# Moving a feed-forward tail, a transposition and some projections later in the written order of a two-layer sandwich kernel

## The chip, the cores and the metric

The kernel runs on the 8 cores of one Trainium2 chip. Every core executes the same program on its own batch element (1024 tokens of 128 features), and the cores exchange nothing. The metric is the device time in microseconds (us) of the slowest core. The engines of a core are named as the profile names them: PE (matrix engine; PEld is its weight load), DVE (vector engine), ACT (scalar engine), POOL (GpSimd), SP (which here only issues DMA transfers). Each engine works through its own list of instructions in order.

## What is computed

Four residual blocks follow each other, `x = x + layernorm(block(layernorm(x)))`: a linear attention (LA), a feed-forward (FF0), a windowed attention (WA) and a second feed-forward (FF1). The windowed attention is where the change lies:

```python
qkv = x @ Wqkv.T + bqkv                   # 16 heads of 8 features
scores = q . k[n - offset] * scale + pos_bias   # 68 offsets, 0..64 and 96, 128, 192
scores = where(n - offset >= 0, scores, -inf)
out = softmax(scores) @ v[n - offset]
gate = sigmoid(x @ Wgate.T + bgate)
return flat(out) * gate @ Wout.T + bout
```

## The kernel before

The 1024 tokens are worked on in two halves, c = 0 and 1, of 512 tokens (four tiles of 128). After FF0's last matmuls a list of steps begins that `attention_order` (from L832) writes. Every step gets a number, its place in time, by a call `at(time, ...)`; the list is sorted by that number, and each engine then works through its own part of every step in this one order. So the numbers are no due times: they only say what stands ahead of what on each engine's list. The steps are:

- `cat c which g`: three 128x512 matmuls (L91 to L93) that project half c to keys or queries of head group g, then one ACT instruction (L1158) and one DVE instruction (L1192) that write `kcat` or `qcat`. `v c b` and `gate c` are the projections for values (24 or 6 short matmuls, copied to `vhalf` by L1206) and gate (three 128x512 matmuls and a sigmoid on ACT, L1163). All of half 1 need the transposed x of half 1.
- a turn n = 0 to 7 is a pair (half c, head group g), n = 4c + g. `part Q n` and `part K n` are four DMA issues each on SP that lay queries or keys out (`q_apart`, `k_apart`). `top n u` (u = 0 to 7) is a pair of matmuls (L1067) and a pair of reductions on DVE (L1221) that find the largest score. `negate n` (DVE, L1230 and L1233) negates the maxima into `negpair`. `place n` spreads them out on POOL (L1013, `spread`), and PE adds them up into the bank TR (L1076). `settle n` (DVE, L1241) adds this to `qcat`.
- a round r = 0 to 3 is two turns. `prob r u p` is two bias matmuls (L1092) and two or more score matmuls (L1099), and an exponential on ACT (L1171). `weigh` multiplies by the values (L1118).
- `tail FF0 1 k` ends FF0 for half 1. For this half much of it is POOL's (`POOL_TAILS`): with k = 0 DVE scales the sum (L315) and takes moments (L259 to L265), and POOL computes a root (L278), four normalizations (L370) and the addition to x (L377). With k = 2 DVE takes moments of the new x, and POOL computes a root and the normalized `xn`. With k = 1 and 3 nothing is issued. `turn WA 1` transposes that `xn` on PE (L383, four instructions), and ACT (L388) and DVE (L392) split it in two parts.

prob, cat, v and gate share a ring of three banks: each waits until the step three ahead of it in the ring has been read out. TR is shared by `place`, `turn WA 1`, `back` and others: each waits until the one ahead has been read out. A `place` on POOL also waits until PE is done with the place ahead, since `spread` is one buffer. `part Q n` waits on SP for its `cat` and, from n = 2 on, for the tops of turn n-2.

Of the kernel before, what the change touches and what calls it, by code (L numbers as in the profile page):

```python
# [52 lines left out]
LA, FF0, WA, FF1 = range(4)  # L53
# [46 lines left out]
def build(nc, a, out, table):  # L100
    with ExitStack() as ctx:
# [694 lines left out]
        QUERY, KEY = 0, 1  # L796
# [35 lines left out]
        def attention_order():  # L832

            timed = []

            def at(time, *step):
                timed.append((time, len(timed), step))
            for c, g, time in ((0, 2, -0.72), (0, 3, -0.5), (1, 0, 0.05), (1, 1, 0.3), (1, 2, 0.95), (1, 3, 1.2)):  # L840
                at(time, "cat", c, KEY, g)
                at(time + 0.1, "cat", c, QUERY, g)
            for c, time in ((0, -0.4), (1, 1.3)):
                for b in range(len(V_WINDOWS)):
                    at(time + 0.1 * b, "v", c, b)
            at(-0.35, "gate", 0)
            at(-0.02, "gate", 1)
            for k in range(TAIL):
                at((-0.6, -0.45, -0.3, -0.2)[k], "tail", FF0, 1, k)
            at(-0.1, "turn", WA, 1)  # L850
            for n in range(len(TURNS)):
                r, begin = n // 2, 0.44 * n - 1.02
                at(max(begin - 0.3, -1.1 + 0.01 * n), "part", QUERY, n)
                at(max(r - 0.96, -0.9) + 0.01 * n, "part", KEY, n)
                for u in range(QBANKS):
                    at(begin + 0.4 * u / QBANKS, "top", n, u)
                at(begin + 0.41, "negate", n)
                at(begin + 0.52 if n else -0.31, "place", n)
                at(begin + 0.6 if n else -0.22, "settle", n)
            for n in range(len(ROUNDS)):  # L860
                for k, (u, p) in enumerate((u, p) for u in range(U) for p in range(4)):
                    at(n + k / 16, "prob", n, u, p)
                for u in range(1, U, 2):
                    at(n + (4 * u + 6.5) / 16, "weigh", n, u)
                at(n + 1.25, "collect", n)
                at(n + 1.4, "back", n)
            at(2.5, "flat_turn", 0)
            at(2.6, "project_out", 0)
            for k in range(TAIL):
                at(2.7 + 0.15 * k, "tail", WA, 0, k)  # L870
            at(3.4, "turn", FF1, 0)
            timed.sort()
            return [step for _, _, step in timed]
# [16 lines left out]

        last = len(ROUNDS) - 1
        order += attention_order()
        assert order.pop() == ("back", last)
        order += feed_forward(1, {
# [566 lines left out]
```

## Time and profile before

| | |
|---|---|
| three runs | 355.68, 358.54, 359.31 us (median 358.54) |
| profiled execution, its own time | 358.57 us |
| its span (core 4, the slowest; the others 350.2 to 355.4) | 356.8 us |
| busy share of the span | PE 84%, PEld 67%, DVE 56%, ACT 44%, POOL 29% |
| chain that ended last, by engine | PE 54%, DVE 22%, POOL 10%, issue 6%, ACT 5%, DMA 2% |

The span is the time from the first to the last instruction of the slowest core; the run's own time is 1.77 us longer, which is what lies around the span. Times in rows are microseconds from the start of the span. In a row of the timeline the first two numbers are the start and the duration; a number in brackets is how long the engine was idle just before the row, and behind the arrow stands what ended that. Several instructions of a kind are merged into one row (x4). The attention's written order runs from about 162 to 294 us.

### The profile page before, as it was taken

To read this page: it belongs to the slowest core of one execution; us is meant where nothing else is said; L and a number is where in the kernel's file an instruction comes from. 1 tells how busy PE (TensorE), PEld (TensorE's weight loads), DVE (VectorE), ACT (ScalarE), POOL (GpSimd) and SP (SyncE) were. 2 spreads that over 40 slices of the span, in tenths; PEclk is the share of its full clock that TensorE was granted. 3 is DMA by queue.
4 is the path that set the end of the run, shared out by engine and by line. 5 is a ranking of instruction groups with operands and counts; after the bars stand their busy time and mean duration, and the time that the engine had idled before them with its cause. 6 is when DMAs were issued, how large, how long until landed. Compare 5 with 4: busy or idle time off the path is not lost.

```text
span 356.8 us, 5257 instructions; the slowest of 8 cores (350.2 to 356.8 us)
## 1 busy us (share of the span) xinstructions
PE 298.3 (84%) x1928; PEld 240.5 (67%) x1928; DVE 198.1 (56%) x665; ACT 156.3 (44%) x248; POOL 104.4 (29%) x99
## 2 busy tenths in 40 slices
PE   0699999987499699697694989999879898979991
PEld 0399877687377477485683877878758766757781
DVE  0820102479777737866845668787641106483865
ACT  2254344600157458442310754533325538645860
POOL 1377300222315102740436022412227200430331
PEclk9999999999579789988655899999989999989997
DMA  6799900000000000004304012731840000000001
GB/s 173 179 229 275 172 13 3 0 2 0 2 0 0 1 2 0 0 0 92 57 2 88 0 32 53 137 58 35 181 118 2 2 0 2 0 0 2 0 29 31
DMA packets 40178, 17.58 MB, mean 49 GB/s; under 512 B 28788, under 2 KB 37080, under 8 KB 40152
## 3 DMA queue, kind: packets, MB, share of 16 engines
q1 hardware_dynamic: 35656, 10.08, 14.1%
q0 software_dynamic: 4208, 6.51, 8.1%
q10 hardware_dynamic: 288, 0.65, 0.7%
q8 instruction: 15, 0.25, 0.3%
q14 instruction: 11, 0.09, 0.1%
HBM read 12.09 MB, written 0.55 MB: 35 GB/s over the span
## 4 chain that ended last, share of the span: by engine, by line
PE 54%; DVE 22%; POOL 10%; issue 6%; ACT 5%; DMA 2%; POOLq 0%; DVEq 0%
PE ps L1092 6%; PE ps L435 4%; PE ps L1118 4%; PE ps L91 4%; PE ps L92 3%; PE ps L1099 3%; PE ps L93 3%; POOL rstd L278 3%; DVE z L352 3%; DVE ps L1221 3%; POOL hid_lo L791 3%; DVE stats L259 3%; PE ps L1067 3%; PE ps L696 2%; PE ps L695 2%
## 5 line engine op out<-in xcount | busy, mean ns | idle before, releaser
L1171 ACT ACTIVATE prob<-ps 128x512 f32<-128x512 f32 (+2 forms) x64 | 35.7, 560 | 44.0 <-PE ps L1099 42.6
L695 PE MATMUL ps<-hid_hi,h 128*128 128x512 f32 x128 | 53.7, 419 | 1.4 <-POOL hid_lo L791 1.4
L278 POOL TENSOR_TENSOR rstd<-rstd,minus_half 128x4 f32<-128x4 f32 x18 | 18.7, 1038 | 117.0 <-DVE rstd L265 117.0
L696 PE MATMUL ps<-hid_lo,h 128*128 128x512 f32 x128 | 52.3, 409 | 0.0
L1221 DVE CUSTOM_DVE_ANT_0 ps<-ps,bias_q 128x224 f32<-128x224 f32 (+6 forms) x128 | 43.6, 397 | 11.7 <-PE ps L1067 11.4
L383 PE MATMUL ps<-ident,xn 128*128 128x128 f32 x32 | 8.9, 407 | 28.3 <-DVE xn L284 23.7
L1067 PE MATMUL ps<-kcat,q_apart 128*128 128x224 f32 (+6 forms) x128 | 28.0, 320 | 5.2 <-DMA q_apart<-qcat 3.0
L695 PEld LDWEIGHTS ps<-hid_hi,h 128*128 128x128 f32 x128 | 25.3, 197 | 9.9 <-POOL hid_lo L791 3.1
L757 ACT ACTIVATE hid_hi<-ps,ff_scale 128x512 fp32r<-128x512 f32 x32 | 22.3, 696 | 21.4 <-PE ps L696 21.4
L791 POOL TENSOR_TENSOR hid_lo<-gelu,hid_hi 128x512 fp32r<-128x512 f32 x16 | 20.2, 1293 | 38.6 <-ACT gelu L761 38.6
L1099 PEld LDWEIGHTS ps<-qcat,k_apart 128*128 128x128 f32 x152 | 26.9, 193 | 5.2
L1067 PEld LDWEIGHTS ps<-kcat,q_apart 128*128 128x128 f32 x128 | 23.5, 225 | 8.9 <-DMA q_apart<-qcat 5.5
L696 PEld LDWEIGHTS ps<-hid_lo,h 128*128 128x128 f32 x128 | 25.2, 197 | 5.4
L388 ACT CAST xt_hi<-ps 128x512 fp32r<-128x512 f32 x8 | 4.7, 585 | 51.7 <-PE ps L383 51.7
L1013 POOL TENSOR_TENSOR spread<-negpair,own_query 128x1024 fp32r<-128x1024 f32 x8 | 15.3, 1910 | 39.6 <-DVE negpair L1233 39.6
L1092 PE MATMUL ps<-bias_k_hi,turned 128*128 128x512 f32 (+1 forms) x64 | 26.7, 417 | 0.0
L1099 PE MATMUL ps<-qcat,k_apart 128*128 128x256 f32 (+3 forms) x152 | 26.7, 271 | 0.0
L383 PEld LDWEIGHTS ps<-ident,xn 128*128 128x128 f32 x32 | 5.1, 175 | 31.8 <-issue 14.3
L772 DVE SCALAR_TENSOR_TENSOR full<-ps,ff_scale,gated 128x512 f32<-128x512 f32 x16 | 12.0, 751 | 25.0 <-ACT gated L746 24.5
L1092 PE MATMUL ps<-bias_k_lo,turned 128*128 128x512 f32 (+1 forms) x64 | 24.8, 388 | 0.0
L761 ACT ACTIVATE gelu<-ps,ff_scale 128x512 f32<-128x512 f32 x32 | 22.3, 696 | 0.5 <-POOL hid_lo L791 0.5
L352 DVE TENSOR_SCALAR z<-z,mean_var,rstd 128x128 f32<-128x128 f32 x16 | 16.2, 1073 | 8.1 <-POOL rstd L278 8.1
(161 smaller groups left out, 677.3 us busy)
## 6 DMA issues: line engine op xcount, KB each, us to landing
h<-in_L_h1t POOLq DMA_DIRECT2D x2, 1024.0 KB, 11.8
h<-in_L_h2t POOLq DMA_DIRECT2D x2, 1024.0 KB, 13.2
q_apart<-qcat SPq DMA_DIRECT2D x32, 64.0 KB, 2.2
k_apart<-kcat SPq DMA_DIRECT2D x16, 88.0 KB, 2.8
bias_k_lo_raw<-bias_by_distance SPq DMA_DIRECT2D x2, 512.0 KB, 17.3
k_apart<-kcat SPq DMA_DIRECT2D x16, 64.0 KB, 2.1
wk_raw<-in_L_WK ACTq DMA_DIRECT2D x1, 512.0 KB, 5.6
x<-in_x SPq DMA_DIRECT2D x2, 256.0 KB, 8.0
```

Source lines behind the costliest of these rows:

```text
L278: nc.gpsimd.tensor_tensor(rstd[:, cols], rstd[:, cols], minus_half[:, :], ALU.pow).then_inc(rstd_ready, 1)
L352: nc.vector.tensor_scalar(z[:, t, :], z[:, t, :], mean_var[:, t, 0:1], rstd[:, t:t + 1], ALU.subtract, ALU.mult).then_inc(dve_own.sem, dve ...
L695: pe.matmul(ps[:, bank, :], w[:, k, o * P:(o + 1) * P], hid_hi[i][src][:, k, :], start=(k == 0), stop=False)
L696: return pe.matmul(ps[:, bank, :], w[:, k, o * P:(o + 1) * P], hid_lo[i][src][:, k, :], start=False, stop=(k == NB - 1))
L757: nc.scalar.activation(hid_hi[i][layer % 2][:, o, :], ps[:, bank, :], ACT.Gelu, scale=scale[:, 1 + layer, o:o + 1]).then_inc(s.gelu_hi, 1)
L761: nc.scalar.activation(gelu[i][:, n % 2, :], ps[:, bank, :], ACT.Gelu, scale=scale[:, 1 + layer, o:o + 1]).then_inc(s.gelu_full, 1)
L791: nc.gpsimd.tensor_tensor(hid_lo[i][1][:, o, :], gelu[i][:, n % 2, :], f32(hid_hi[i][1][:, o, :]), ALU.subtract).then_inc(s.gelu_lo, 1)
L1067: mm = pe.matmul(ps[:, k % 3, s * QWIN:s * QWIN + cols], q_apart[n % 2][:, 2 * u + s, :], kcat[:, g, lo:lo + cols], start=True, stop=True)
L1092: pe.matmul(both, turned[:, :], bias[:, pair:pair + 1, 0:wide].broadcast_to([P, 2, wide]), start=(k == 0), stop=False, skip_group_check=True)
L1099: mm = pe.matmul(o[:, part], k_apart[n % 4][:, p % 2, j - base // KB, :], qcat[:, TURNS[n][1], c * CH + queries.start:c * CH + queries.sto ...
L1171: nc.scalar.activation(prob[:, k % SLOTS, cols], ps[:, ring_bank(step), cols], ACT.Exp).then_inc(prob_ready, 1)
L1221: nc.vector.tensor_tensor_reduce(out=o, in0=o, in1=backwards(bias_q[:, g, 0:cols]), scale=1.0, scalar=-FAR, op0=ALU.add, op1=ALU.max, accu ...
```

## The change

Only numbers in `attention_order` change, so the same instructions are issued, in another order:

```diff
-for c, g, time in ((0, 2, -0.72), (0, 3, -0.5), (1, 0, 0.05), (1, 1, 0.3), (1, 2, 0.95), (1, 3, 1.2)):
+for c, g, time in ((0, 2, -0.5), (0, 3, 0.0), (1, 0, 0.46), (1, 1, 0.66), (1, 2, 1.0), (1, 3, 1.2)):
     at(time, "cat", c, KEY, g)
-    at(time + 0.1, "cat", c, QUERY, g)
+    at(time + 0.08, "cat", c, QUERY, g)
...
-at(-0.02, "gate", 1)
+at(0.85, "gate", 1)
 for k in range(TAIL):
-    at((-0.6, -0.45, -0.3, -0.2)[k], "tail", FF0, 1, k)
+    at((-0.55, -0.02, 0.1, 0.2)[k], "tail", FF0, 1, k)
-at(-0.1, "turn", WA, 1)
+at(0.31, "turn", WA, 1)
 for n in range(len(TURNS)):
     r, begin = n // 2, 0.44 * n - 1.02
-    at(max(begin - 0.3, -1.1 + 0.01 * n), "part", QUERY, n)
+    at(max(begin - 0.3, -1.1 + 0.01 * n, 0.56 if n == 4 else -2), "part", QUERY, n)
...
-    at(begin + 0.52 if n else -0.31, "place", n)
-    at(begin + 0.6 if n else -0.22, "settle", n)
+    at(begin + 0.52, "place", n)
+    at(begin + 0.6, "settle", n)
```

Round 0 has the numbers 0 to 1 here. The second tail, the transposition, `gate 1` and the projections of half 1 go from numbers around 0 to numbers inside the round, the key and query projections of half 0's groups 2 and 3 go later, and `place 0` goes from -0.31 to -0.50. On SP the order of the rows stays the same.

PE where turn 1 begins, before: the first rows are `top 1 4`, then `gate 0`, `top 1 5`, `place 0` (L1076) and the start of `v 0 1`.

```order
L1067 MATMUL ps<-kcat,q_apart_50 128x224 x2
L91 MATMUL ps<-xt_hi,wvg_hi 128x512
L92 MATMUL ps<-xt_lo,wvg_hi 128x512
L93 MATMUL ps<-xt_hi,wvg_lo 128x512
L1067 MATMUL ps<-kcat,q_apart_50 128x224 x2
L1076 MATMUL ps<-spread,row_of 128x512 x2
L91 MATMUL ps<-wvg_hi,xt_hi 128x128
```

PE at the same place in the change: `top 1 0` and `top 1 1` (the rows 128x32 to 128x128), `cat 0 K 2`, `place 0`, `top 1 2`, `top 1 3`, and the start of `cat 0 Q 2`.

```order
L1067 MATMUL ps<-kcat,q_apart_50 128x32
L1067 MATMUL ps<-kcat,q_apart_50 128x64
L1067 MATMUL ps<-kcat,q_apart_50 128x96
L1067 MATMUL ps<-kcat,q_apart_50 128x128
L91 MATMUL ps<-xt_hi,wqk_hi 128x512
L92 MATMUL ps<-xt_lo,wqk_hi 128x512
L93 MATMUL ps<-xt_hi,wqk_lo 128x512
L1076 MATMUL ps<-spread,row_of 128x512 x2
L1067 MATMUL ps<-kcat,q_apart_50 128x160
L1067 MATMUL ps<-kcat,q_apart_50 128x192
L1067 MATMUL ps<-kcat,q_apart_50 128x224 x2
L91 MATMUL ps<-xt_hi,wqk_hi 128x512
```

So `place 0` now stands behind two tops and one projection of turn 1's start, and ahead of `top 1 2` to `top 1 5`, `cat 0 Q 2`, `v 0 0` and `gate 0`, which it followed before.

DVE at the start of tail FF0 1 0 (L315 to L265), as a piece of the difference (- before, + the change); the rows 128x32 and 128x64 are `top 1 0`.

```order
+L1221 ISA ps,top<-ps,bias_q 128x32
+L1221 ISA top 128x1
+L1221 ISA ps,top<-ps,bias_q 128x64
+L1221 ISA top 128x1
 L315 TENSOR_TENSOR z<-ps,w_scale 128x512
 L259 BN_STATS stats<-z 128x6 x4
 L262 BN_AGGR mean_var<-stats 128x2 x4
 L265 TENSOR_SCALAR rstd<-mean_var 128x4
-L1221 ISA ps,top<-ps,bias_q 128x32
-L1221 ISA top 128x1
-L1221 ISA ps,top<-ps,bias_q 128x64
-L1221 ISA top 128x1
```

The tail's first part now stands behind `top 1 0` instead of ahead of it.

POOL, as a piece of the difference: the first two rows are the end of tail FF0 1 0, the spreads (L1013) are those of `place 0` onward, and L278 with the L370 row below it is tail FF0 1 2.

```order
 L370 TENSOR_SCALAR z<-z,mean_var,rstd 128x128 x4
 L377 TENSOR_TENSOR x<-x,z 128x512
-L1013 TENSOR_TENSOR spread<-negpair,own_query 128x1024
+L1013 TENSOR_TENSOR spread<-negpair,own_query 128x1024 x2
 L278 TENSOR_TENSOR rstd<-rstd,minus_half 128x4
 L370 TENSOR_SCALAR xn<-x,mean_var,rstd 128x128 x4
-L1013 TENSOR_TENSOR spread<-negpair,own_query 128x1024 x4
+L1013 TENSOR_TENSOR spread<-negpair,own_query 128x1024 x3
```

The first spread stays behind the tail's first part; the second spread moves ahead of its second part.

## Rows read from the trace of the kernel before

**Rows 1.** Busy time of each engine by stretch; columns stand in the first row

```profile
core 4: us, PE busy (x) PEld busy (x) DVE busy (x) ACT busy (x) POOL busy (x), PEclk, DMA share, GB/s
...
180.00:200.00 20.00, 14.74 (x53) 12.05 (x52) 9.68 (x50) 3.77 (x6) 7.97 (x8) 0.53 0.20 40
200.00:220.00 20.00, 18.80 (x135) 15.35 (x134) 14.77 (x71) 10.46 (x19) 3.83 (x2) 1.00 0.16 28
```

**Rows 2.** Timeline of PE, turn 1 and the transposition

```profile
172.24 1.11 PE L1067 MATMUL ps<-kcat,q_apart 128*128 128x32 f32 x4 [2.96 <-DMA q_apart<-qcat]
...
174.54 1.03 PE L1067 MATMUL ps<-kcat,q_apart 128*128 128x160 f32 x4
...
181.98 1.22 PE L1076 MATMUL ps<-spread,row_of 128*128 128x512 f32 x2 [0.43 <-POOL spread L1013]
...
186.94 0.57 PE L1067 MATMUL ps<-kcat,q_apart 128*128 128x32 f32 x2
190.31 0.45 PE L383 MATMUL ps<-ident,xn 128*128 128x128 f32 x1 [2.80 <-DVE qcat L1241]
```

**Rows 3.** Timeline of SP's queue, turn 1's query layout

```profile
168.11 21.16 SPq L971 DMA_DIRECT2D q_apart<-qcat  x12
```

**Rows 4.** Timeline of DVE, the end of negate 0 and the tail's start

```profile
171.65 0.17 DVE L1233 SCALAR_TENSOR_TENSOR negpair<-top,negpair 128x16 fp32r<-128x16 f32 x1
171.74 0.68 DVE L315 TENSOR_TENSOR z<-ps,w_scale 128x512 f32<-128x512 f32 x1
```

**Rows 5.** Timeline of POOL, the two parts of the tail

```profile
178.78 1.27 POOL L377 TENSOR_TENSOR x<-x,z 128x512 f32<-128x512 f32 x1 [0.50 <-POOL z L370]
180.01 1.91 POOL L1013 TENSOR_TENSOR spread<-negpair,own_query 128x1024 fp32r<-128x1024 f32 x1
188.24 1.03 POOL L278 TENSOR_TENSOR rstd<-rstd,minus_half 128x4 f32<-128x4 f32 x1 [6.31 <-DVE rstd L265]
189.37 3.14 POOL L370 TENSOR_SCALAR xn<-x,mean_var,rstd 128x128 f32<-128x128 f32 x4
```

**Rows 6.** Timeline of DVE, the end of turn 1, and a projection's last step

```profile
185.76 0.88 DVE L1206 TENSOR_TENSOR vhalf<-ps,bv_b 64x256 f32<-64x256 f32 x2 [3.37 <-PE ps L93]
...
188.19 0.40 DVE L1221 CUSTOM_DVE_ANT_0 ps<-ps,bias_q 128x224 f32<-128x224 f32 x1
...
189.55 0.68 DVE L1241 TENSOR_TENSOR qcat<-qcat,ps 128x512 fp32r<-128x512 f32 x1
190.15 0.21 DVE L1206 TENSOR_TENSOR vhalf<-ps,bv_b 64x64 f32<-64x64 f32 x1
...
190.47 0.17 DVE L1233 SCALAR_TENSOR_TENSOR negpair<-top,negpair 128x16 fp32r<-128x16 f32 x1
...
200.78 0.75 DVE L1192 SCALAR_TENSOR_TENSOR kcat<-ps,bqk,upper 128x512 fp32r<-128x512 f32 x1 [0.28 <-ACT upper L1158]
```

**Rows 7.** Timeline of PE, place 1 to the start of round 1

```profile
194.53 1.19 PE L1076 MATMUL ps<-spread,row_of 128*128 128x512 f32 x2 [1.17 <-DVE xt_lo L392]
...
197.23 0.63 PE L1092 MATMUL ps<-bias_k_hi,turned 128*128 128x512 f32 x1
...
198.91 0.44 PE L91 MATMUL ps<-xt_hi,wqk_hi 128*128 128x512 f32 x1
...
199.66 0.38 PE L1067 MATMUL ps<-kcat,q_apart 128*128 128x224 f32 x2
199.88 0.40 PE L1092 MATMUL ps<-bias_k_hi,turned 128*128 128x512 f32 x1
...
200.58 0.38 PE L1067 MATMUL ps<-kcat,q_apart 128*128 128x224 f32 x2
...
221.31 0.40 PE L1092 MATMUL ps<-bias_k_hi,turned 128*128 128x512 f32 x1
...
281.54 0.66 PE L383 MATMUL ps<-ident,xn 128*128 128x128 f32 x4 [0.91 <-DVE flat L1251]
```

**Rows 8.** Timeline of ACT, the last gate and the first exponential

```profile
198.18 1.28 ACT L1171 ACT_TABLE_LOAD   x1
199.47 0.60 ACT L1171 ACTIVATE prob<-ps 128x512 f32<-128x512 f32 x1
199.97 0.78 ACT L1158 ACTIVATE upper<-ps,bqk_low,low 128x512 fp32r<-128x512 f32 x1
```

## The prediction, as it was made before the result was known

> **What bounds the kernel now.** I read the stretches first, to see where the matrix engine (PE) is slow or idle, then the timelines of PE, DVE, POOL, ACT and SP in the stretch that the change touches, and last the order of the changed program beside it. From 200 us on PE is busy 18.80 of 20 us at full clock, but from 180 to 200 us only 14.74, at a granted clock of 0.53, which is nearly always the 1.2 GHz level [rows 1]. That stretch is the one that the change rewrites. PE waits there twice for something that the change touches: 0.43 us for the first spread, and 2.80 us ahead of the transposition [rows 2], then another 1.17 us ahead of place 1 [rows 7]. From round 0 on PE is nearly full, so a shift of PE's work at the start of round 1 (221.31 us, [rows 7]) goes through to the end: nothing behind it starts at a fixed time, and of the order behind it only two projections move by a step each.
>
> The whole question is therefore by how much PE arrives at the start of round 1 earlier or later. I follow PE through the new order.
>
> **1. Up to top 1 0: no change.** Turn 1 starts when its queries have landed. SP issues them from 168.11 us, behind turn 0's keys [rows 3], and PE starts at 172.24 us after 2.96 us of idleness [rows 2]. SP's order is the same, and the four projections that it waits for here are untouched. Moving `cat 0 K 2` and `cat 0 Q 2` behind this point only makes the wait longer. Still 172.24.
>
> **2. Place 0: a new wait of 8.7 us.** Before, tail FF0 1 0 starts on DVE at 171.74 [rows 4], and POOL ends it with the addition to x at 178.78 + 1.27 = 180.05 [rows 5]: 8.31 us. The spread for place 0 then takes 1.91 us [rows 5], and PE starts place 0 at 181.98 [rows 2]. The inputs of that spread were there at 171.65 + 0.17 = 171.82 [rows 4], so POOL kept it waiting for about 8 us behind the tail. In the change POOL still has the tail ahead of the spread, and DVE starts the tail only behind top 1 0. That is after 172.24 and before the four matmuls of tops 1 0 and 1 1 end at 173.35 [rows 2]; I take 173.0. So the tail ends at 173.0 + 8.3 = 181.3 and the spread at 183.2. PE has only two tops and one projection ahead of place 0; the same amount of work stood between 172.24 and 174.54 before [rows 2]. PE idles from 174.5 to 183.2, and everything behind it waits with it: top 1 2 to 1 7, `cat 0 Q 2`, values, gate. Before, that work filled these 8.7 us.
>
> **3. From place 0 to top 2 1: 13.1 us.** The deferred work is what ran from 174.54 to 186.94 + 0.57 = 187.51, less the 0.43 us wait, so 12.54 us [rows 2] with equal forms, at the low clock, plus one more top of 0.57 us (like 186.94, [rows 2]). I keep the low clock, since PE comes out of a longer wait than before. 183.2 + 13.1 = 196.3.
>
> **4. Place 1: 4.1 us later than before.** Its spread needs turn 1's maxima. Before, DVE began to copy `v 0 1` at 185.76 [rows 6], 1.75 us before PE had finished at 187.51. With one more top behind it that copy now begins at 196.3 - 0.57 - 1.75 = 194.0. Then come 0.88 us for the copy, and what ran from 188.19 to 190.47 + 0.17 = 190.64 without the 0.60 us of L1241 (189.55 to 190.15), which is now done earlier: 1.85 us [rows 6]. The tail's moments stand no longer in between. That gives 196.7, and 198.65 with the spread of 1.91 us. Before, the transposition with its wait and the split held place 1 until 194.53 [rows 7]. That wait is gone, and the new one ends 4.1 us later. From place 1 to the first probability it is 2.70 us as before (194.53 to 197.23, [rows 7]): place, a top and three 128x512 matmuls, now `cat 0 K 3` instead of the gate. Round 0 starts at 201.35 instead of 197.23. The clock rose 4.4 us after place 1 (at 198.91, where matmuls take 0.40 to 0.44 us, [rows 7]); I take the same here, so the part of the round at the low clock is equal.
>
> **5. Round 0 takes 7.1 us more than its 24.1 us** (197.23 to 221.31, [rows 7]):
> - Added work on PE: `cat 0 Q 3` and `gate 1` at 0.75 each (198.91 to 199.66) and four transpositions, 0.66: 2.16 us [rows 7].
> - Turn 3's queries: `cat 0 Q 3` now stands only three tops and three probabilities ahead of top 3 0. A probability takes 0.70, a top 0.22 [rows 7], the first ones about twice that at the low clock. The projection ends at 201.35 + 1.4 + 0.9 + 0.7 + 0.75 = 205.1. ACT's 0.78 [rows 8] and DVE's 0.75 [rows 6] make it 206.6, and SP's issues and the landing 4.13 (168.11 to 172.24, [rows 2, 3]): 210.75. PE has 3 x 0.92 = 2.76 us of work and is there at 207.85: a wait of 2.9. By bounds 2 to 4.
> - The transposition: behind `cat 0 Q 3` DVE takes the moments, which with the handover to POOL take 188.24 - (185.76 + 0.88) = 1.6 [rows 5, 6]; POOL needs 189.37 + 3.14 - 188.24 = 4.27 [rows 5]. So `xn` is complete at 206.6 + 1.6 + 4.27 = 212.5. PE arrives at 211.0 and could be done at 211.65: a wait of 1.0, by bounds 0 to 2.
> - `gate 1` among exponentials: ACT loads one table for the sigmoid and one to go back, 2 x 1.28 = 2.56, and the exponential follows 1.29 us after the load starts [rows 8]. Before there was one change of table for both gates. Three banks of the ring hide a part, so between 0 and 2.56; I take 1.0.
> - Round 0's present waits, at most 20 - 18.80 = 1.2 us [rows 1], I leave as they are.
>
> On the tables the Trainium skill (ScalarE: Activation LUTs, section What ACT_TABLE_LOAD costs) states more than the row: besides 1.283 us for the load some 1.38 us to drain, 2.66 us a change. By that the term of 1.0 would be about 2.1 and the sum below 12.3. The row shows the exponential right behind the load, and I stay with it.
>
> **Sum.** 4.1 + 2.16 + 2.9 + 1.0 + 1.0 = 11.2 us, added to the profiled execution's own 358.57, which is the runs' median of 358.54 within 0.03: **369.8 us**.
>
> **Rivals.**
> A. The clock is up early. If the work behind place 0 ran at 2.4 GHz, PE would need half of 13.1, and DVE would be the limit. Between place 0 and negate 1 DVE has six tops of 0.68 (two took 188.19 to 189.55), 0.60, 0.75, two copies of 0.88 and 0.5 for the rest, 7.7 us [rows 6], from about 184.4. The spread ends at 194.0, and 1.35 instead of 2.70 us later round 0 starts at 195.4, 1.8 us earlier than now. With 7.1 that is +5.3: 363.9. For it: the block begins with 3 us of long matmuls. Against it: the same mix ran at the low level before up to 198.9 [rows 2, 7], and PE now comes from 8.7 us of idleness.
> B. The clock falls again behind the wait for turn 3's queries. The two waits of 2.96 and 2.80 us were each followed by matmuls at the low level (place 0 and 1 last 1.22 and 1.19 us, [rows 2, 7]). If PE again needs 4.4 us to come back, it loses half of that: 372.0. Against it: the work ahead of this wait is denser than ahead of those two.
> The Trainium skill (TensorE: Matmul & The Clock Gate, section Loop structure matters more than you think) has it as a rule that a wait for a transfer between bursts of matmuls makes the next burst run cold. By it B's time would come; the two waits of this trace agree, but none of them stands inside a dense round.
> C. Not slower: the spread of place 0 does not stand behind the tail. If POOL did it at 171.82, or anyhow before about 174.5, PE would find it ready, be through with the block at 174.54 + 13.1 = 187.6, and reach place 1 2.35 us later at 190.0: 4.5 us earlier than now. Round 0's 7.1 would leave +2.6: 361.2, and a higher clock on that denser work would bring it to 358 or somewhat less. It decides where the spread starts: each us before 181.3 gives back one. Against it speak the 8 us that this spread waited behind the same tail [rows 4, 5], and the order of POOL's rows.
>
> **How the numbers follow.** Chances: forecast 0.54, B 0.17, A 0.16, C 0.13. About 1% (3.6 us) is what a measurement can tell from no change here. Forecast, A and B are all slower by more than that, 0.87; of C I count 0.09 within 1% and 0.04 faster. The predicted time is the forecast's. The range reaches from A's 363.9 down a little, to 363.5, and up over B with some of the upper bounds (4 for the queries, 2.56 for the tables) to 373.5; C and what lies above are left out.
>
> **What would show it.** In the changed profile PE should idle 8 to 9 us ahead of the first L1076, released by POOL's spread, with the spread starting near 181. Place 1 should start near 198.6, the transposition should stand inside round 0 behind a wait of about 3 us for `q_apart`, ACT should show four table loads where there were two between 175 and 235, and round 1 should start near 232.5. If the wait ahead of the first L1076 is under 3 us, step 2 is wrong, and with it the sign. If the matmuls between 184 and 196 take 0.4 us for 512 columns, A is right; if they take 0.63 behind the wait for turn 3, B is.

## The result, and the profile after

The change takes **369.92 us** (median of 4 runs, 368.38 to 370.81), the kernel before 358.76 beside it: a ratio of 1.0299, interval 1.0262 to 1.0335. The forecast was 369.8. The profiled execution took 368.38 us, with a span of 366.6 us on core 1, the slowest; the other cores lie between 364.5 and 366.5, so all eight became slower. Here and below, a run in which the cores of one die show a much lower granted clock than those of the other is left out of times and ratios (among the runs of the experiments one each of e4, e8 and e10).

The busy time by stretch of that core shows the loss around the rewritten order, beside [rows 1]:

```profile
core 1: us, PE busy (x) PEld busy (x) DVE busy (x) ACT busy (x) POOL busy (x), PEclk, DMA share, GB/s
160.00:180.00 20.00, 6.99 (x26) 4.51 (x24) 10.62 (x57) 2.10 (x3) 5.41 (x7) 0.61 0.24 47
180.00:200.00 20.00, 15.60 (x58) 14.12 (x59) 9.43 (x45) 2.75 (x3) 3.76 (x2) 0.50 0.08 14
200.00:220.00 20.00, 16.76 (x80) 14.19 (x80) 12.84 (x58) 10.25 (x15) 6.03 (x6) 0.78 0.20 40
220.00:240.00 20.00, 18.88 (x155) 14.65 (x154) 13.85 (x59) 12.73 (x21) 4.44 (x3) 1.00 0.39 74
```

PE is idle for 13 of the 20 us up to 180, is then at the low clock level for a whole stretch (0.50), and loses some 2 us of busy time and a fifth of the clock from 200 to 220, where it was at 1.00 before. From 220 us on it is about as full as in the last stretch of [rows 1]. PE's timeline of this core, with the rows that answer to [rows 2, 7] (top 1 0, place 0, place 1, the first probability of round 0, top 3 0, the transposition, the round's later matmuls, round 1):

```profile
170.72 1.11 PE L1067 MATMUL ps<-kcat,q_apart 128*128 128x32 f32 x4 [4.27 <-DMA q_apart<-qcat]
...
172.60 0.63 PE L93 MATMUL ps<-xt_hi,wqk_lo 128*128 128x512 f32 x1
181.91 1.22 PE L1076 MATMUL ps<-spread,row_of 128*128 128x512 f32 x2 [8.68 <-POOL spread L1013]
...
197.45 1.22 PE L1076 MATMUL ps<-spread,row_of 128*128 128x512 f32 x2 [2.41 <-POOL spread L1013]
...
200.18 0.63 PE L1092 MATMUL ps<-bias_k_hi,turned 128*128 128x512 f32 x1
...
205.85 0.40 PE L1092 MATMUL ps<-bias_k_lo,turned 128*128 128x512 f32 x1
209.42 0.64 PE L1067 MATMUL ps<-kcat,q_apart 128*128 128x32 f32 x2 [2.94 <-DMA q_apart<-qcat]
...
211.09 0.48 PE L383 MATMUL ps<-ident,xn 128*128 128x128 f32 x1 [0.30 <-POOL xn L370]
...
211.80 0.63 PE L1092 MATMUL ps<-bias_k_lo,turned 128*128 128x512 f32 x1
...
213.50 0.63 PE L1092 MATMUL ps<-bias_k_lo,turned 128*128 128x512 f32 x1
...
215.86 0.40 PE L1092 MATMUL ps<-bias_k_lo,turned 128*128 128x512 f32 x1
...
231.93 0.50 PE L1092 MATMUL ps<-bias_k_hi,turned 128*128 128x512 f32 x1
```

The 8.68 us stand ahead of place 0, released by POOL's spread, and so they do on every core (8.67 to 8.69). On this core the clock was low ahead of them already (0.63 us for 512 columns at 172.60), so the wait did not bring it down; it was low before and stayed low behind it. POOL's timeline says why PE waits, beside [rows 5]:

```profile
178.73 1.26 POOL L377 TENSOR_TENSOR x<-x,z 128x512 f32<-128x512 f32 x1 [0.51 <-POOL z L370]
179.94 1.91 POOL L1013 TENSOR_TENSOR spread<-negpair,own_query 128x1024 fp32r<-128x1024 f32 x1
195.49 1.91 POOL L1013 TENSOR_TENSOR spread<-negpair,own_query 128x1024 fp32r<-128x1024 f32 x1 [13.64 <-DVE negpair L1233]
```

The first spread again follows the tail's last row without a gap: POOL was busy with the tail, not waiting for maxima. The second one is released by DVE's negation.

ACT's timeline around gate 1, beside [rows 8]:

```profile
227.54 1.28 ACT L1163 ACT_TABLE_LOAD   x1
229.54 0.69 ACT L1163 ACTIVATE gate_t<-ps,bg 128x512 f32<-128x512 f32 x1 [0.72 <-PE ps L93]
230.25 1.28 ACT L1171 ACT_TABLE_LOAD   x1
231.54 0.55 ACT L1171 ACTIVATE prob<-ps 128x192 f32<-128x192 f32 x2
```

There are four table loads between 175 and 235 us, at 186.09, 201.21, 227.54 and 230.25. The first of the two rows' loads is done before PE has the gate's matmuls ready (0.72 us of waiting behind it). Behind the second the exponential starts 1.29 us after the load did.

### The profile page after: what moved, and what is told of

Same layout as the page of the kernel before. It is cut to its first block, busy times and chain, and to the rows that moved or that the text cites. A ratio compares the mean times of both kernels' runs of the same rounds, so it can differ in the third digit from the quotient of the medians.

```text
span 366.6 us, 5260 instructions; the slowest of 8 cores (364.5 to 366.6 us)
## 1 busy us (share of the span) xinstructions
PE 297.7 (81%) x1928; PEld 239.3 (65%) x1928; DVE 198.7 (54%) x665; ACT 158.6 (43%) x250; POOL 104.2 (28%) x99
## 4 chain that ended last, share of the span: by engine, by line
PE 51%; DVE 21%; POOL 10%; issue 6%; ACT 5%; SPq 3%; DMA 3%; POOLq 0%; ACTq 0%; DVEq 0%
PE ps L1092 6%; PE ps L91 4%; PE ps L435 4%; PE ps L1118 4%; PE ps L93 4%; PE ps L92 4%; PE ps L1099 3%; DVE z L352 3%; POOL rstd L278 3%; POOL hid_lo L791 3%; POOL spread L1013 3%; DVE stats L259 2%; PE ps L1067 2%; DVE ps L1221 2%; PE ps L695 2%
## 5 line engine op out<-in xcount | busy, mean ns | idle before, releaser
L278 POOL TENSOR_TENSOR rstd<-rstd,minus_half 128x4 f32<-128x4 f32 x18 | 18.6, 1036 | 118.0 <-DVE rstd L265 118.0
L1067 PE MATMUL ps<-kcat,q_apart 128*128 128x224 f32 (+6 forms) x128 | 28.9, 325 | 9.7 <-DMA q_apart<-qcat 7.5
L1067 PEld LDWEIGHTS ps<-kcat,q_apart 128*128 128x128 f32 x128 | 23.7, 228 | 14.4 <-DMA q_apart<-qcat 10.6
L757 ACT ACTIVATE hid_hi<-ps,ff_scale 128x512 fp32r<-128x512 f32 x32 | 22.2, 694 | 21.2 <-PE ps L696 21.2
L1158 ACT ACTIVATE upper<-ps,bqk_low,low 128x512 fp32r<-128x512 f32 x16 | 12.4, 778 | 41.1 <-PE ps L93 40.9
L1013 POOL TENSOR_TENSOR spread<-negpair,own_query 128x1024 fp32r<-128x1024 f32 x8 | 15.3, 1907 | 48.0 <-DVE negpair L1233 48.0
L383 PE MATMUL ps<-ident,xn 128*128 128x128 f32 x32 | 8.2, 390 | 24.1 <-DVE xn L284 22.9
```

What stands on the lines that cost most here:

```text
L278: nc.gpsimd.tensor_tensor(rstd[:, cols], rstd[:, cols], minus_half[:, :], ALU.pow).then_inc(rstd_ready, 1)
L757: nc.scalar.activation(hid_hi[i][layer % 2][:, o, :], ps[:, bank, :], ACT.Gelu, scale=scale[:, 1 + layer, o:o + 1]).then_inc(s.gelu_hi, 1)
L1013: nc.gpsimd.tensor_tensor(spread, negpair[:, n % 2, :, :, None].broadcast_to([P, 2, CH // QB, QB]), own_query[:, None, None, :].broadcast_ ...
L1067: mm = pe.matmul(ps[:, k % 3, s * QWIN:s * QWIN + cols], q_apart[n % 2][:, 2 * u + s, :], kcat[:, g, lo:lo + cols], start=True, stop=True)
```

## The experiments

Ratios are to the kernel before, run beside each; "the change" is 369.92.

**e1: the spread ahead of the tail.** One number of the change moves the tail's first part behind place 0, so that POOL's list has the spread first. On DVE the tail then stands behind top 1 1 and the last step of `cat 0 K 2` too.

```diff
-    at((-0.55, -0.02, 0.1, 0.2)[k], "tail", FF0, 1, k)
+    at((-0.49, -0.02, 0.1, 0.2)[k], "tail", FF0, 1, k)
```

> The changed kernel with one number different: tail FF0 1 0 at -0.49 instead of -0.55, so that the spread of place 0 stands ahead of the tail on POOL. Theory (step 2: the first spread waits behind the tail, and PE with it): PE's wait of 8.7 us ahead of the first L1076 is gone or under 1 us, round 0 keeps its 31 to 32 us, and the time is 360 to 363.5 us. Rival (the wait only stands where PE would lose the time anyway, and the loss is round 0's): the wait is gone but a wait of like length comes ahead of place 1, and the time stays at 367 to 370.

361.18 us (359.76 to 362.76), ratio 1.0057 (1.0034 to 1.0080): 8.7 us less than the change. PE's timeline of core 2, the slowest:

```profile
174.19 1.12 PE L1067 MATMUL ps<-kcat,q_apart 128*128 128x32 f32 x4 [4.30 <-DMA q_apart<-qcat]
...
176.49 1.05 PE L1076 MATMUL ps<-spread,row_of 128*128 128x512 f32 x2
...
179.21 0.28 PE L93 MATMUL ps<-wvg_hi,xt_lo 128*128 128x128 f32 x1
...
202.55 0.64 PE L1067 MATMUL ps<-kcat,q_apart 128*128 128x32 f32 x2 [3.01 <-DMA q_apart<-qcat]
```

Place 0 has no wait any more, 2.3 us after top 1 0, and turn 3's queries are waited for as in the change. The wait at place 0 is POOL's order, and by the medians a price as large as the wait reaches the end. The values' short matmuls behind place 0 run at the high level here (0.28 us).

**e2: place 0 back where it was**, in the change, and **e5: place 0 alone**, in the kernel before. The lines for `settle` go likewise (-0.22 for n = 0, and begin + 0.6).

Of e2:

```diff
-    at(begin + 0.52, "place", n)
+    at(begin + 0.52 if n else -0.31, "place", n)
```

Of e5:

```diff
-    at(begin + 0.52 if n else -0.31, "place", n)
+    at(begin + 0.52, "place", n)
```

> The changed kernel with place 0 and settle 0 back at the numbers of before (-0.31 and -0.22), POOL's order as in the change. Theory: PE does its tops, values and gate while the spread is made, waits some 2 us instead of 8.7 ahead of place 0, but round 0 keeps its 31 to 32 us: 363 to 366.5 us. Rival (all of the loss is place 0's wait): about the kernel before, 358 to 360. Rival (none of it): 369 to 370.

> The kernel before with place 0 and settle 0 at the change's -0.50 and -0.42, and nothing else. Theory (a spread asked for too early stalls PE by itself): PE waits 7 to 8 us ahead of the first L1076, the transposition's wait comes behind it and stays near 2.8, and the time is 4 to 7 us above before, 363 to 366. Rival (the early place costs nothing where the tail is as early as before, since the transposition's wait shrinks by as much): 358 to 360.

e2: 363.83 us, ratio 1.0136 (1.0098 to 1.0173). e5: 365.31 us, ratio 1.0163 (1.0130 to 1.0197). Both times lie in the theory's ranges: place 0 alone carries more than half of the loss, and undoing it gives 6.1 us back. In e2 3.3 to 4.3 us of waiting are left, not the 2 expected; the tail still starts later than before. In e5 PE's timeline (core 7) has the wait, and behind it the transposition waits for `xn` as it did before:

```profile
184.01 1.22 PE L1076 MATMUL ps<-spread,row_of 128*128 128x512 f32 x2 [8.61 <-POOL spread L1013]
...
196.45 0.45 PE L383 MATMUL ps<-ident,xn 128*128 128x128 f32 x1 [3.69 <-POOL xn L370]
```

The same core of the kernel before:

```profile
180.97 0.73 PE L1076 MATMUL ps<-spread,row_of 128*128 128x512 f32 x2 [2.94 <-POOL spread L1013]
```

That row shows what [rows 2] could not: the 0.43 us ahead of place 0, and the low clock there (1.22), are those of core 4. On the other seven cores of the kernel before PE waited 0.9 to 3.1 us there, and place 0 took 0.73 to 0.74. In e5 it waits 7.4 to 8.6 us, on average of the cores 5.7 more, and the kernel loses 5.9. The transposition's wait lies between 2.8 and 3.7 us in both.

**e3: turn 3's projections earlier**, in the change: `cat 0 K 3` and `cat 0 Q 3` go ahead of round 0.

```diff
-for c, g, time in ((0, 2, -0.5), (0, 3, 0.0), (1, 0, 0.46), (1, 1, 0.66), (1, 2, 1.0), (1, 3, 1.2)):
+for c, g, time in ((0, 2, -0.5), (0, 3, -0.15), (1, 0, 0.46), (1, 1, 0.66), (1, 2, 1.0), (1, 3, 1.2)):
```

> The changed kernel with cat 0 K 3 and cat 0 Q 3 at -0.15 and -0.07 instead of 0.0 and 0.08, so that turn 3's queries are laid out about two microseconds of PE work earlier. Theory (a wait of about 3 us of round 0 is the layout of turn 3's queries): that wait goes, some of it comes back as a wait for xn at the transposition, and the time is 366 to 368.5 us, 1.5 to 3.5 less than the changed kernel. Rival (that wait is covered by the transposition's, which is late for its own reasons): 369 to 370.5.

366.02 us, ratio 1.0193 (1.0144 to 1.0243): 3.9 us less than the change. PE's timeline of core 4:

```profile
185.09 1.22 PE L1076 MATMUL ps<-spread,row_of 128*128 128x512 f32 x2 [8.68 <-POOL spread L1013]
...
206.82 0.38 PE L1067 MATMUL ps<-kcat,q_apart 128*128 128x32 f32 x2 [0.42 <-DVE top L1221]
208.12 0.30 PE L383 MATMUL ps<-ident,xn 128*128 128x128 f32 x1 [0.92 <-POOL xn L370]
```

The wait for `q_apart` is gone and the 8.68 stay. What was hidden behind the former comes to light: the transposition now waits for `xn`, 0.92 us and then 0.39, 0.30 and 0.30. The 3.9 us are not the price of the wait for `q_apart` alone, though: both projections now stand ahead of place 1, where PE waited 2.41 us for the spread in the change and waits 1.09 here.

**e6: both edits, e1's and e3's.**

> The changed kernel with the edits of both e1 and e3: the spread ahead of the tail, and turn 3's queries laid out earlier. Theory (two separate waits that add up): e1's 361.2 less e3's gain of 2 to 4 us, 357.5 to 360, about the kernel before. Rival (both undo the same wait): 360.5 to 362.

358.01 us, ratio 0.9963 (0.9942 to 0.9984). e1 and e3 took away 8.7 and 3.9 us, and together 11.9: two separate gains that nearly add up. With both the change is 0.4% faster than the kernel before.

**e4: gate 1 alone**, in the kernel before.

```diff
-at(-0.02, "gate", 1)
+at(0.85, "gate", 1)
```

> The kernel before with one number different: gate 1 at 0.85 instead of -0.02, inside round 0 as in the change. ScalarE then changes its table four times instead of twice. Prediction's term: 1.0 us for the wait of PE on the ring, the projection itself only moves, so 0.5 to 2 us more, 359.5 to 361 us. Rival (the three banks hide it): within 0.3 us of before. Rival (each change costs more than the 1.28 us of the load): 2.5 us or more.

Ratio 1.0025 (0.9993 to 1.0057), +0.9 us with a range from -0.3 to 2.0. The interval holds no effect as well as most of the bounds of the term; it excludes the full 2.56. The profiled execution is sharper: from place 1 to round 1 the eight cores take 26.4 to 27.4 us, as they did before (26.8 to 27.4), so the gate's new place cost PE nothing that shows there.

**e7 and e10: matmuls in PE's pause ahead of place 0.** The change, with matmuls that nobody reads: in a bank that is free there, begun once FF0's tail has read it. e7 has 20 of them, e10 34.

```diff
 elif what == "place":
     _, n = step
+    if n == 0:
+        pe.wait_ge(ffs[0].z_ready, NC)
+        for _ in range(20):
+            pe.matmul(ps[:, PV, :], wqk_hi[:, 0, 0, :], xt_hi[:, xspan(0)], start=True, stop=True, skip_group_check=True)
     pe.wait_ge(negtop_spread, n + 1)
```

> The changed kernel with 20 matmuls of 128x512 that nobody reads, put on PE ahead of place 0 into a bank that is free there, so that PE is busy during its wait; the waits of all engines stay. If the granted clock is held low by the idleness, the 13.1 us between place 0 and top 2 1 shrink to 8 to 10 on all cores, place 1 starts 2 to 4 us earlier where it is late now, and the time is 364 to 367.5 us. If the clock is low because of the work that follows (short matmuls), the time stays at 369 to 371.

> The change with 34 instead of 20 unread 128x512 matmuls in front of place 0, started when FF0's tail has read its bank; they are to last until the spread comes, so that PE has no pause of over 1 us left ahead of place 0. Theory 1 (idleness ahead of place 0 is what puts the work behind it at the low clock): place 0 and cat 0 Q 2 then run at the high level on every core (0.7 and 0.4 us), place 0 to place 1 takes 10.5 to 12.5 us on all cores, and the time falls to 364 to 367.5. Theory 2 (the short matmuls behind place 0 let the clock fall whatever ran ahead of them): place 0 runs at the high level, the values' matmuls fall back to 0.41 us within some 4 us, place 0 to place 1 stays at 13 us or more on the slowest core, and the time stays at 368 to 371.

e7 took 369.71 us, ratio 1.0294 (1.0251 to 1.0336): no difference, which is the time expected if the work behind place 0 were the reason. But it doesn't decide, since a pause was left. PE's timeline of core 0 (the row with x20 is the filler, its line number that of `place`):

```profile
176.33 6.41 PE L1076 MATMUL ps<-xt_hi,wqk_hi 128*128 128x512 f32 x20
185.21 0.73 PE L1080 MATMUL ps<-spread,row_of 128*128 128x512 f32 x2 [2.47 <-POOL spread L1013]
...
186.22 0.40 PE L91 MATMUL ps<-xt_hi,wqk_hi 128*128 128x512 f32 x1
...
186.72 0.63 PE L93 MATMUL ps<-xt_hi,wqk_lo 128*128 128x512 f32 x1
187.15 0.31 PE L91 MATMUL ps<-wvg_hi,xt_hi 128*128 128x128 f32 x1
187.25 0.42 PE L92 MATMUL ps<-wvg_lo,xt_hi 128*128 128x128 f32 x1
```

The clock rises within the filler, which is therefore done too soon, and a pause of 2.2 to 3.4 us is left. Here place 0 still runs fast, and 1.5 us later the clock falls (0.40, then 0.63; the short matmuls 0.42). On core 6 place 0 was slow at once. On cores 1, 3 and 5, with 2.2 to 2.4 us of pause, the clock stayed up, and place 1 followed 10.7 us after place 0. e10 leaves no pause. Its core 0:

```profile
172.84 8.98 PE L1076 MATMUL ps<-xt_hi,wqk_hi 128*128 128x512 f32 x34
181.77 0.73 PE L1080 MATMUL ps<-spread,row_of 128*128 128x512 f32 x2
...
183.25 0.39 PE L93 MATMUL ps<-xt_hi,wqk_lo 128*128 128x512 f32 x1
...
183.65 0.28 PE L93 MATMUL ps<-wvg_hi,xt_lo 128*128 128x128 f32 x1
...
192.46 1.22 PE L1080 MATMUL ps<-spread,row_of 128*128 128x512 f32 x2 [2.28 <-POOL spread L1013]
...
205.28 0.43 PE L1067 MATMUL ps<-kcat,q_apart 128*128 128x32 f32 x2 [3.01 <-DMA q_apart<-qcat]
```

Now all eight cores run the block at the high level (short matmuls 0.27 to 0.28 instead of 0.41), and place 1 follows 10.6 to 10.7 us after place 0, where the change had 15.5 on core 1. So the low level of this block goes with the pause ahead of it, not with the kind of the work: theory 1 as to the mechanism, and e1's short matmuls of 0.28 us agree. The time is 367.4 us (364.9 to 369.0), ratio 1.0256 (1.0165 to 1.0347), at the upper edge of theory 1's range and not surely different from the change. In the profiled executions the way from top 1 0 to the end takes 189.1 to 192.5 us on the eight cores, in the change 192.5 to 195.8, so there some of the gain does reach the end. PE, now faster, waits 1.32 us for the queries of turn 2, which is new, and 2.28 us for the spread at place 1 (2.41 in the change), which then runs at the low level again (1.22). The wait at turn 3 is the same.

**e8: the tail early**, in the kernel before; nothing but DVE's order changes.

```diff
-    at((-0.6, -0.45, -0.3, -0.2)[k], "tail", FF0, 1, k)
+    at((-1.05, -0.45, -0.3, -0.2)[k], "tail", FF0, 1, k)
```

> The kernel before with one number changed: tail FF0 1 0 goes from behind negate 0 to ahead of turn 0's tops (-0.6 to -1.05). Theory (a wait is worth only what PE loses at it): in the kernel before, PE's wait ahead of place 0 is 0.43 us, so an earlier tail can give back at most that; DVE's 2.1 us of the tail then stand ahead of turn 0's maxima and may cost as much as they give. 357.5 to 361, which is 1 us faster to 2 slower than before. Rival (an early tail is by itself what makes the new order of the best kernel fast): 350 to 354.

353.9 us (353.4 to 355.3), ratio 0.9863 (0.9806 to 0.9920): 4.9 us faster, a miss for the theory, which had a gain of at most 0.43, and just inside the rival's range. PE's timeline of core 4:

```profile
168.46 1.83 PE L1067 MATMUL ps<-kcat,q_apart 128*128 128x224 f32 x6 [2.26 <-DVE top L1221]
...
173.78 0.87 PE L1067 MATMUL ps<-kcat,q_apart 128*128 128x32 f32 x4
...
177.23 0.28 PE L93 MATMUL ps<-wvg_hi,xt_lo 128*128 128x128 f32 x1
...
179.54 0.63 PE L1076 MATMUL ps<-spread,row_of 128*128 128x512 f32 x2
```

The tail's 2.2 us on DVE delay turn 0's tops by 2.26. But PE had to wait 2.96 us for turn 1's queries a little later [rows 2], and that wait is gone: the pause only came earlier. Between top 1 0 and place 0, where before PE came out of that pause, its matmuls now run at the high level: 5.76 us (173.78 to 179.54) instead of 9.74 with the wait for the spread (172.24 to 181.98, [rows 2]). The theory had missed two things. It took the wait ahead of place 0 from core 4 alone (0.43 us); on the other cores it was 0.9 to 3.1 (see e5), and it is gone on all eight. And on core 4 most of the 4 us are the clock's: the work from top 1 0 to place 0 took 9.3 us there and takes 5.8 now.

**e9: a new order**, from the kernel before: the tail behind turn 0's first two tops, turn 3's projections ahead of turn 2's, place 0 earlier, both gates in a row.

```diff
-for c, g, time in ((0, 2, -0.72), (0, 3, -0.5), (1, 0, 0.05), (1, 1, 0.3), (1, 2, 0.95), (1, 3, 1.2)):
+for c, g, time in ((0, 2, -0.61), (0, 3, -0.84), (1, 0, 0.05), (1, 1, 0.31), (1, 2, 0.95), (1, 3, 1.2)):
-    at(time + 0.1, "cat", c, QUERY, g)
-for c, time in ((0, -0.4), (1, 1.3)):
+    at(time + (0.1 if c else 0.075), "cat", c, QUERY, g)
+for c, time in ((0, -0.49), (1, 1.3)):
-at(-0.35, "gate", 0)
-at(-0.02, "gate", 1)
+at(-0.09, "gate", 0)
+at(-0.08, "gate", 1)
-    at((-0.6, -0.45, -0.3, -0.2)[k], "tail", FF0, 1, k)
+    at((-0.92, -0.45, -0.4, -0.2)[k], "tail", FF0, 1, k)
-    at(max(begin - 0.3, -1.1 + 0.01 * n), "part", QUERY, n)
+    at(max(begin - 0.3, -1.1 + 0.01 * n) if n != 1 else -0.95, "part", QUERY, n)
-    at(begin + 0.52 if n else -0.31, "place", n)
-    at(begin + 0.6 if n else -0.22, "settle", n)
+    at((-0.43, -0.06, 0.44)[n] if n < 3 else begin + 0.52, "place", n)
+    at(begin + 0.6 if n else -0.4, "settle", n)
```

> The kernel before in another order: tail FF0 1 0 starts on DVE as soon as its sum is there (at -0.92, ahead of most of turn 0's tops), so that the tail and the spread are done while PE waits for turn 1's queries; turn 1's queries are laid out ahead of turn 0's keys; projections of half 0 and the gate fill what was idle. If the waits for the tail, the spread and the transposition are what PE loses between 162 and 197 us, place 1 starts 5 to 7 us earlier than before and the time is 348 to 353 us. If that stretch is bound by its work at the low clock, 356 to 359.

**346.76 us** (346.22 to 349.51), ratio 0.9656 (0.9622 to 0.9690): faster than both kernels, and below the 348 to 353 that were expected. PE's timeline of core 6, one of the two slowest:

```profile
176.02 0.73 PE L1076 MATMUL ps<-spread,row_of 128*128 128x512 f32 x2 [0.27 <-POOL spread L1013]
...
183.97 0.48 PE L383 MATMUL ps<-ident,xn 128*128 128x128 f32 x1 [0.34 <-POOL xn L370]
...
188.52 0.68 PE L1092 MATMUL ps<-bias_k_hi,turned 128*128 128x512 f32 x1
```

Round 0 begins 8.7 us earlier than before [rows 7], and on the eight cores it takes 21.2 to 22.0 us where the kernel before took 24.1 to 24.7. The expectation had named only the earlier place 1.

**e11: e9 with the tail behind negate 0 again.**

```diff
-    at((-0.92, -0.45, -0.4, -0.2)[k], "tail", FF0, 1, k)
+    at((-0.6, -0.45, -0.4, -0.2)[k], "tail", FF0, 1, k)
```

> The best order (346.76) with one number changed: tail FF0 1 0 back from -0.92 to -0.6, behind negate 0. On DVE it then starts near 174.6 instead of 165.4 us. Theory (place 0's spread stands behind the tail on POOL, so an early place 0 needs an early tail): the tail ends near 174.6 + 8.3 = 182.9 and the spread near 184.8, PE waits some 8 to 9 us ahead of place 0 where it waited 0.27, and some of it is got back from DVE's waits behind: 352 to 356. Rival (the gain is the places' and projections' new numbers, whatever the tail): 346 to 349.

354.12 us, ratio 0.9860 (0.9793 to 0.9927), within the theory's range: 7.4 of e9's 12.3 us hang on this one number. PE's timeline of core 7:

```profile
183.38 1.22 PE L1076 MATMUL ps<-spread,row_of 128*128 128x512 f32 x2 [7.10 <-POOL spread L1013]
```

It is the change's wait in another order, though shorter than the 8 to 9 us expected.

## Why the prediction was right

The steps can be read as distances from top 1 0, since the cores of one execution reach it at times that differ by up to 3.6 us:

| from top 1 0 to | before, core 4 | predicted | after, core 1 |
|---|---|---|---|
| place 0 | 9.74 | 10.96 | 11.19 |
| place 1 | 22.29 | 26.41 | 26.73 |
| round 0 | 24.99 | 29.11 | 29.46 |
| round 1 | 49.07 | 60.3 | 61.21 |

- **Step 1** (top 1 0 unchanged): on core 1 it came 1.5 us earlier than on core 4 before. The 12.1 us of the last row are therefore 10.6 by the clock, and what follows round 1 took 0.8 less (134.7 instead of 135.5): the 9.8 us by which the span grew.
- **Step 2** (a wait of 8.7 us, the tail ahead of the spread on POOL): 8.68, and e1 shows the cause by taking it away. Its 361.2 is also what rival C gave for this case; C itself is out.
- **Step 3** (place 0 to place 1 at the low clock): 15.54 us against 15.45. The reason given, that PE comes out of a wait, is what e10 shows, with one addition: on core 1 the clock was low ahead of the wait already. Rival A was right on half the chip: on cores 4 to 7 the clock rose in this block (granted 0.74 from 183 to 197 us on those cores, 0.50 to 0.62 on the others), and place 1 came after 12.1 to 12.9 us instead of 15.1 to 15.5. The slowest core decides, and that was one of the others. With the high clock on all cores (e10) place 1 came 10.65 us after place 0, close to A's 10.8 (183.2 to 194.0), and as A had it with PE waiting for the spread. A's time of 363.9 didn't come with it.
- **Step 4** (place 1 4.1 us later, round 0 2.70 behind it): 4.4 and 2.73.
- **Step 5** (round 0 7.1 us longer): 7.7 on core 1 (31.75 against 24.08), but by other terms. Round 0 of core 4 before and of core 1 in the change:

```profile
core 4: us, PE busy (x) PEld busy (x) DVE busy (x) ACT busy (x) POOL busy (x), PEclk, DMA share, GB/s
197.23:221.31 24.08, 22.88 (x155) 18.96 (x153) 16.93 (x80) 13.30 (x23) 3.83 (x2) 0.96 0.13 23
core 1: us, PE busy (x) PEld busy (x) DVE busy (x) ACT busy (x) POOL busy (x), PEclk, DMA share, GB/s
200.18:231.93 31.75, 27.39 (x165) 22.18 (x163) 21.26 (x94) 17.63 (x27) 7.95 (x7) 0.86 0.23 43
```

PE's idle time grew from 1.20 to 4.36 us. Of that the wait for turn 3's queries is 2.94 (forecast 2.9) and the transposition's 0.30 (forecast 1.0): turn 3's queries held PE up just ahead of it, and only without that wait (e3) did `xn` show, with 1.9 us in all on core 4. All other waits of the round come to 1.12 us, against 1.20 before, so the tables cost PE nothing that shows (forecast 1.0). PE's busy time grew by 4.5 us, of which 2.16 is the forecast's added work. The other 2.3 are the clock: rival B's mechanism came, and the sign that the prediction had named for it. Behind the wait for turn 3 the matmuls took 0.63 us until 213.50 and 0.40 again at 215.86. The forecast had no term for that; B's own estimate of it, 2.2 us, was close.

So the mechanism was right up to round 0 and incomplete in it. That the sum still holds there is luck: two terms that were too high by 1.7 us together stood beside one of 2.3 that was missing. B's 372.0 missed because it added the clock to a sum that still had those two terms in it. That the median came within 0.2 us of the forecast is chance as well: the two profiled executions lie 9.8 us apart, the medians 11.2.

The Trainium skill (TensorE: Matmul & The Clock Gate, section Loop structure matters more than you think) says that a long wait for a transfer ahead of matmuls, 8 us in its example, makes them run cold. The rows behind the wait of 2.94 us agree; e7's cores 1, 3 and 5, where the clock stayed up behind 2.2 to 2.4 us, show that a shorter wait need not do it. The Trainium skill (ScalarE: Activation LUTs, section What ACT_TABLE_LOAD costs) states 2.66 us for a change of table. The trace doesn't show that much: the exponential begins 1.29 us after the load's start (230.25 to 231.54).

Left open: why, behind equal waits, the clock rose in the block on cores 4 to 7 and late or not at all on the others, and how much e10's faster block is worth in the medians, since its runs lie 4 us apart.

## What to carry to other kernels

Before a step is moved in a written order, read what stands ahead of it on the list of the engine that feeds it. Place 0 was moved past PE's work, and its spread stayed where it was, behind a tail that takes 8.3 us on DVE and POOL. The tail was what had to move: its own inputs were there earlier, and one number for it alone brought 1.4% (e8). A pause of PE can cost more than its length: the work behind it often ran at half the clock here, for 6 us in round 0 of the change, so a pause is best merged with one that can't be avoided. And a wait is read on all cores before it is given a price: the slowest core's 0.43 us ahead of place 0 stood for 0.9 to 3.1 on the others.

## What was not expected of the hardware

Behind a block of 34 dense matmuls, within which the clock rose, it stayed up for the 6 us of mostly short matmuls that followed (e10). With 20 of them and a pause of 2.5 us the clock was still up for 1.5 us behind the pause and fell only then (e7, core 0). So here the low level began some matmuls after the pause that it goes with, and a row at full clock directly behind a wait doesn't show that the wait was free. In the change's profile four cores came out of equal waits of 8.68 us with the clock rising in the block, and on the other four it rose late or not at all.
